# Two uneven rounds of experts in the second layer of a macaron transformer

## The edit

Round 2 takes 20 tiles and round 3 takes 12, where both took 16. The plan of the linear attention follows: round 2's routing has a fifth group of tiles, which waits for that group's statistics (`lstats 4`), and round 3's routing starts with one group in it, not two. Scatters of round 2 go one and two per step by turns. Round 2's 40 gathers are laid over the same 32 half units of round 3, five in four.

```diff
-SIZES, FIRST = (20, 12, 16, 16), (0, 20, 0, 16)
+SIZES, FIRST = (20, 12, 20, 12), (0, 20, 0, 20)
...
-LOOP_TILES = 16
+LOOP_TILES = {1: 16, 3: 20}
...
     def plan_linear(k):
...
-        extra = later.get(n, []) + scatters[:1]
-        scatters = scatters[1:]
+        count = 1 + n % 2
+        extra = later.get(n, []) + scatters[:count]
+        scatters = scatters[count:]
...
         if ("lstats", 3) in out:
-            routes += [None] * ROUTE_WAIT + spread(route_part(2, 2, 4)) + [None] + spread(route_slots(2))
+            routes += [None] * ROUTE_WAIT + spread(route_part(2, 2, 4))
+        if ("lstats", 4) in out:
+            routes += [None] * ROUTE_WAIT + spread(route_part(2, 4, 5)) + [None] + spread(route_slots(2))
         if ("lstats", 5) in out:
-            routes += [None] * ROUTE_WAIT + spread(route_part(3, 0, 2))
+            routes += [None] * ROUTE_WAIT + spread(route_part(3, 0, 1))
...
     def plan_loop(k, r):
...
     elif r == 2:
-        works = [list(route_part(3, 2, 4)) + list(route_slots(3))]
+        works = [list(route_part(3, 1, 3)) + list(route_slots(3))]
     else:
-        for n, piece in enumerate(transfers("gath", r - 1)[:LOOP_TILES * TOPK]):
-            slots[n].append(piece)
-        for at in range(LOOP_TILES):
-            n = TOPK * at + 5
+        tiles, turns = LOOP_TILES[r], 2 * LOOP_TILES[1]
+        for n, piece in enumerate(transfers("gath", r - 1)[:tiles * TOPK]):
+            slots[n * turns // (tiles * TOPK)].append(piece)
+        for at in range(tiles):
+            n = (TOPK * at + 1) * turns // (tiles * TOPK) + 4
             slots[n].append(("cadd", r - 1, at))
```

More of the change, by code:

```diff
@@ L55 @@
 EXPERT_COLS = 2 * HIDDEN + HIDDEN // P * DIM
-assert not any(units % NG for units in UNITS) and LOOP_TILES in (SIZES[2], 16)
+assert not any(units % NG for units in UNITS) and LOOP_TILES[3] == SIZES[2]
 Q_PARTS = (0, 1, 0, 1, 2, 0)
@@ L399, in plan_linear @@
     later = {}
-    gathered = [(0, at) for at in range(LOOP_TILES, SIZES[0])] + [(1, at) for at in range(SIZES[1])]
+    gathered = [(0, at) for at in range(LOOP_TILES[1], SIZES[0])] + [(1, at) for at in range(SIZES[1])]
     for i, (r, at) in enumerate(gathered):
```

## The program it belongs to

```python
x = x + 0.5 * _L1_ffn_ref(_layernorm(x), ...)   # mixture of experts, rounds 0 and 1
x = x + _L1_attn_ref(_layernorm(x), ...)        # causal linear attention
x = x + 0.5 * _L1_ffn_ref(_layernorm(x), ...)   # mixture of experts, rounds 2 and 3
# _L1_ffn_ref: EXPERTS = 8, TOP_K = 2, HIDDEN = 256
scores_topk, idx = jax.lax.top_k(scores, TOP_K)          # per token
up = moe_linear(xf, ids, w_up); u, gate = split(up)
down = moe_linear(u * silu(gate), ids, w_down)
out = sum(down * softmax(scores_topk)) + skip
```

## The kernel as it stood

| | |
|---|---|
| time, median of 3 runs | 1284.92 us (1284.26 to 1287.82) |
| span of the profiled execution | 1267.4 us |
| TensorE busy | 1039.7 us, 82% |
| ScalarE busy | 805.9 us, 64% |
| VectorE busy | 657.0 us, 52% |
| GpSimd busy | 373.5 us, 29% |
| scatters (L1672) | 128, 971 ns each |
| gathers (L1683) | 128, 964 ns each |

### One profiled run, no edit

The page is one execution under the profiler, slowest core; times in us unless marked ns, Lnnn a source line. Parts: engine busy times, 40 slices in busy tenths (PEclk is TensorE's granted clock), DMA queues, the critical chain, the costliest instruction groups (busy, mean ns, idle before and its releaser), DMA issues. The chain is left out here.

```text
span 1267.4 us, 23481 instructions
## 1 busy us (share of the span) xinstructions
PE 1039.7 (82%) x8814; PEld 493.5 (39%) x8846; DVE 657.0 (52%) x2128; ACT 805.9 (64%) x1164; POOL 373.5 (29%) x376
## 2 busy tenths in 40 slices
PE   4369988998999999989978988778887885997930
PEld 3242222322222232222156655444544554664620
DVE  5753656376365435323156436668767773633522
ACT  4338887988899999989924745555444442474520
POOL 2100210211110111434010644234431273364435
PEclk9689998999999999999998999789888997998975
DMA  5270370027037500200011333100000011234422
GB/s 147 48 115 1 59 105 2 2 51 108 7 64 135 145 1 19 114 24 26 22 38 51 115 98 92 41 18 16 16 16 1 8 39 53 82 106 114 131 64 66
DMA packets 84829, 74.76 MB, mean 59 GB/s; under 512 B 11440, under 2 KB 78896, under 8 KB 83824
## 3 DMA queue, kind: packets, MB, share of 16 engines
q1 hardware_dynamic: 74924, 55.46, 20.0%
q0 software_dynamic: 8192, 16.79, 4.6%
q10 hardware_dynamic: 1604, 0.99, 0.3%
HBM read 39.26 MB, written 33.95 MB: 58 GB/s over the span
## 5 line engine op out<-in xcount | busy, mean ns | idle before, releaser
L1301 ACT ACTIVATE attn_probs<-ps 128x1024 f32<-128x1024 f32 x512 | 484.6, 1066 | 58.5 <-PE ps L1012 57.1
L1029 PE MATMUL ps<-attn_probs,attn_v 128*18 128x512 f32 x2048 | 272.2, 604 | 9.2 <-DVE room L1260 8.6
L1672 POOL DMA_INDIRECT slots<-moe_xr,moe_slot x128 | 124.3, 971 | 169.0 <-ACT attn_probs L1301 64.9
L1012 PE MATMUL ps<-stack 50*128 50x512 bf16 x1024 | 165.0, 386 | 8.4 <-ACT attn_probs L1301 2.0
L1683 POOL DMA_INDIRECT moe_back<-results,moe_slot x128 | 123.4, 964 | 120.4 <-PE ps L1728 50.0
L1738 PE MATMUL ps<-stack,lin_scores 128*128 x312 | 154.5, 618 | 0.1
L1012 PEld LDWEIGHTS ps<-stack 50*128 50x128 bf16 x1024 | 34.4, 94 | 244.3 <-ACT attn_probs L1301 226.6
L1844 ACT ACTIVATE lin_scores<-ps 128x256 f32<-128x256 f32 x156 | 58.3, 381 | 98.9 <-PE ps L1738 98.9
L1817 DVE TENSOR_TENSOR lin_scores<-ps,lin_scores 128x256 f32<-128x256 f32 x156 | 59.0, 418 | 109.2 <-ACT lin_scores L1844 109.1
L1764 PE MATMUL ps<-stack,lin_scores 128*128 x624 | 85.2, 280 | 4.8 <-ACT lin_heads_out L1857 4.8
L1764 PEld LDWEIGHTS ps<-stack,lin_scores 128*128 128x128 f32 x624 | 77.7, 195 | 6.5 <-issue 6.5
(11 more groups left out here) (235 smaller groups left out, 1520.7 us busy)
## 6 DMA issues: line engine op xcount, KB each, us to landing
moe_gathered<-slots SPq DMA_DIRECT2D x76, 128.0 KB, 2.4
results<-lin_heads_out SPq DMA_DIRECT2D x76, 128.0 KB
stack<-qk_parts SPq DMA_DIRECT2D x36, 256.0 KB, 9.1
qk_parts<-moe_xr SPq DMA_DIRECT2D x32, 128.0 KB, 3.0
qk_parts<-moe_xr SPq DMA_DIRECT2D x16, 192.0 KB, 2.8
stack<-in_expert_w SPq DMA_DIRECT2D x1, 3072.0 KB, 10.4
slots<-zeros SPq DMA_DIRECT2D x1, 3008.0 KB, 12.5
slots<-zeros SPq DMA_DIRECT2D x1, 2496.0 KB, 20.8
```

Of the source, the lines that this page charges most:

```text
L1012: instruction = T.matmul(k.ps[:, SCORE_BANKS[i % 3][s], :], d.stack[b % 2][rows, 1, pair, kt * P:(kt + 1) * P], d.stack[b % 2][rows, 0, pa ...
L1029: instruction = T.matmul(k.ps[32 * j:32 * j + STRIP, PV_BANK, :], d.v[:, b % 2, kt, first:first + STRIP], d.probs[:, n % A_PROBS, j * BANK ...
L1301: A.activation(d.probs[:, n % A_PROBS, 2 * e * BANK:2 * (e + 1) * BANK], k.ps[:, banks[0]:banks[1] + 1, :].rearrange("p a n -> p (a n)"), ...
L1672: G.indirect_dma_start(out=k.dram["slots"][half][0:SLOT_TILES[r] * P], out_offset=bass.IndirectOffsetOnAxis(ap=d.slot[:, FIRST[r] + at, c: ...
```

## Forecast, written ahead of the run

Bounds: GpSimd's back-to-back round 2 scatters, which the first expert unit awaits, and its last gathers one by one. 1284.9 + 26 (later round 2) - 10 (shorter tail) = about 1301 us; predicted 1300.5, range 1293 to 1307.

## Measured

Change in run time: +1.4%.

| | before | after |
|---|---|---|
| time, median | 1284.59 us (1282.65 to 1287.82) | 1304.94 us (1297.79 to 1307.20) |
| ratio of the times | | 1.0141, 95% interval 1.0106 to 1.0177 |
| span of the trace shown | 1267.4 us | 1301.7 us |
| TensorE busy | 1039.7 us, 82% | 1062.6 us, 82% |
| GpSimd busy | 373.5 us, 29% | 372.9 us, 29% |

The change makes the kernel 1.4% slower. The traced execution of the kernel before (span 1267.4 us) was quicker than every timed one, so a second trace of it was taken, with a span of 1289.2 us and a time of 1291.06 us; stages are compared with that one. It lies on the other side, 6.5 us above the median of the kernel before.

A forecast was written before the change was run, and what follows sets the result against it.

The forecast's parts named there:

- Main cause: Start of round 2: placement moves from step 98 to 111, scatters start near 1029 us, round 2 starts about 26 us later.
- The end of the scatters: End of the linear attention: 40 scatters at 1.27 us plus about 5.5 us of other GpSimd work end near 1085.
- What round 2 waits for before the change: Start of round 2: first expert unit waits for the last scatter's landing and load; TensorE starts at 1062.70 after 7.13 us idle.
- the 26 us of delay: Start of round 2: later scatters, ending near 1085, make round 2 start about 26 us later than before.
- Units: Rounds 2 and 3: units go from 20 and 20 to 24 and 16, 40 in all, no change in time.
- Rate: Linear attention's steps: three scatters in two steps need 1.9 us against 1.47 us a step, so the rate cannot catch up.
- Tail: Very end: 24 last gathers instead of 32 give back 8 x 1.25 = 10 us.
- The sum: Whole kernel: 1284.9 + 26 - 10 = about 1301 us.
- The rival: Routing chain moves less, round 2 only 4 us late, tail's 10 us wins: 1279 us; faster by over 0.3% given 0.05.

## Review

### Why the prediction was right about the time, and where its steps missed

The prediction gave 1300.5 us with a range of 1293 to 1307, and the time is 1304.94. The direction and the main cause were right; that the size came so near is in part luck, since several terms of the sum were off and made up for each other.

**Main cause.** Round 2's experts start late, because the placement of its tokens comes later and GpSimd then has 40 scatters to issue one after the other. This held. Placement must wait for a fifth group of tiles; that moves it from step 98 to step 111 of the linear attention, and scatters start at 1029.24 us, for which 1029 was predicted. With the 16 and 16 tiles kept, and the placement put 13 steps later, the kernel took 1299.65 us against 1286.65, 13.0 us more (8.0 to 21.5 us by the interval). That kernel also issued its scatters three in two steps, which by itself changed nothing (see the rate below). The eight more scatters add 10.4 us to the start of round 2: its second unit is transposed at 1101.06 us in the changed kernel and at 1090.62 in that one.

**The end of the scatters.** Predicted was an end near 1085; the last one started at 1095.43 and ended at 1096.39. The step "40 x 1.27 = 51 us, plus about 5.5 us of GpSimd's state and bias work between" was too small by some 11 us. It had no term for a wait: GpSimd sat idle for 9.71 us in front of the bias add of the last group, with ten scatters queued behind it, since the linear attention ended late. Without that wait the 40 scatters took 57.4 us, 7.0 us more than 40 x 1.26, so the 5.5 us was a little low as well. Putting these ten ahead of the add brought the last scatter only to 1091.08, and the linear attention then ended still later; the time, 1303.03 us, can't be told from the changed kernel's.

**What round 2 waits for before the change.** The step "the first expert unit waits for the last of them to land and be loaded" held in the first trace only. That trace, with a span of 1267.4 us, was quicker than every timed execution; in a second one, of 1289.2 us, the last scatter starts at 1070.63 and the linear attention's last product at 1077.01, and the first unit is transposed at 1078.87 with no wait. So in that execution the end of the linear attention, and not the last scatter, bounds the start of round 2, and the 26 us of delay were counted from too early a start, 1062.70 where the second trace has 1078.87. The forecast for the first unit after the change, 1088.7, was also early, since it came at 1099.69. The two errors, 16 and 11 us, partly cancelled: the delay between those two executions is 20.8 us by the first unit and 18.1 by the second, which is the one that waits for VectorE before the change.

**Units.** The step "Units go from 20 and 20 to 24 and 16, 40 in all: no change" was wrong. Round 2 grew by 10.6 us and round 3 shrank by only 5.6. Four units at 3.27 us are 13.1 us, so round 3 lost 7.5 us again. Of these, 2.5 lie behind the last unit's transposes, and 5.0 are its pace: the 15 intervals between the starts of its first 16 units took 49.8 us in the second trace of before and 54.8 after the change, with the gathers of round 2 laid five in four half units beside them. With four in four they took 48.2 us, but the other eight gathers, put behind the units, cost 5.4 us there, and the time was the same, 1304.65 us. This term of about 5 us (10.6 - 5.6) was taken as zero.

**Rate.** Three scatters in two steps were said to be more than GpSimd can issue, so that the higher rate gains nothing. With one per step the time is 1304.46 us, and the last scatter starts at 1096.59 and not at 1095.43. This held.

**Tail.** Eight gathers less at 1.25 us, 10 us, were forecast, and 10.6 us came (47.7 to 37.1 us from the first gather of the last round to the end). This held.

**The sum.** +26 - 10 gave 16; the parts between the second trace of before (1289.2 us) and the one after the change (1301.7 us) are +18.1 + 10.6 - 5.6 - 10.6 = 12.5 us, and the medians differ by 20.4. Single executions of either kernel lie up to some 7 us from their median, so the few microseconds between these sums aren't assigned. Added up the other way, the late placement's 13.0 us by the medians, with the traces' 10.4 for the eight scatters, 5.0 for the units and -10.6 for the tail, make 17.8 us. The rival (vector work that moves with the routing, so that only 4 us are lost) is out: the first scatter started at 1029.24, where the plain count of steps had put it, and round 2's second unit came 18.1 us later than in the second trace of before.

### What to carry to other kernels

When a round of work is made larger so that the last one gets shorter, ask first which data the larger round must wait for: here 10.6 us of tail were bought with a placement 13 steps later, at 13.0 us, eight more transfers ahead of its first unit, at 10.4 us, and about 5 us of slower units. A queue that issues one transfer per 1.26 us is a budget, and a higher rate in the plan doesn't change it. Take lengths from a trace whose span fits the timed executions, and if it lies 17 us below them, as here, treat each of its waits as one possible case.

### What the runs showed of the hardware

While GpSimd issued indirect DMAs back to back, TensorE's results reached the other engines microseconds late. In the last steps of the linear attention, the hand-off from TensorE's sums to ScalarE's copy (from the end of the one to the start of the other, which waits for nothing else) took 6.4 us in the changed kernel (1068.35 to 1074.70), 10.5 us with the ten left scatters put ahead of the last group's work (1074.82 to 1085.36), and 0.1 us with no scatters beside it (1057.16 to 1057.22); the hand-off back from ScalarE took 0.1 us in each. Taking all scatters out of these steps moved the last product from 1079.76 to 1062.28. Gathers came with like waits: with ten in a row beside the last two expert units TensorE waited 2.43 and 5.90 us, and with the same ten as five and five, in the changed kernel, 1.92 us at most.

The first trace of the kernel before has the same scatters, one per 1.26 us, without these waits, so the issue alone doesn't bring them on. Nor does a lower clock alone: from 1010 to 1060 us it was 1.00 in that first trace and 0.79 in the changed kernel, but 0.84 in the one with no scatters beside these steps, where the hand-offs were prompt. What carries the delay isn't shown by any run here, nor whether the recording of the trace has a part in it. The first trace holds 13,895 records of semaphore changes and the seven others 10,591 to 11,134, so it differs from them in this too; the ends of the matmuls in a trace are modelled, so part of the 10.5 us could also be matmuls that ended later than shown. The times agree with the traces that have the waits: 1291.06 us beside a span of 1289.2 before, 1303.54 us beside 1301.7 after.
